# A four-layer graph network on eight cores: own instruction orders for each kind of graph, and ScalarE takes two more sets of layer-norm statistics

## What was changed

The shared order of `gat_step` is split. PE, ACT, DVE and POOL each get an own order for the steps of layer 0 (`first_layer_step`), for the last step but one of layer 3 (`last_step`), and PE and ACT also one for the last step (`end_step`). The orders of `first`, `gat_to_att`, `att_step`, `att_to_gat` and `first_after_att` are permuted as well, and ACT's `exp_gd` is cut into its six instructions, so that they can be placed one by one. (3, 1) and (3, 2) are added to `STATS_BY_SCALAR`: ACT now takes their statistics, and DVE's `normalise_rows` returns at once for them. The arithmetic is otherwise the same, and so is the number of instructions apart from these statistics. Core of the diff:

```diff
-        STATS_BY_SCALAR = ((0, 0), (2, 0), (2, 1), (2, 2), (2, 3), (3, 0))
+        STATS_BY_SCALAR = ((0, 0), (2, 0), (2, 1), (2, 2), (2, 3), (3, 0), (3, 1), (3, 2))
...
         def mean_on_scalar(graph):
+            if not by_scalar(graph):
+                return
+            nc.scalar.wait_ge(shift_ready.sem, shift_ready.at(graph.prev()))
             nc.scalar.wait_ge(y_ready.sem, y_ready.at(graph))
             for t in range(NT):
-                last = nc.scalar.activation(passed[:, t, :], y[:, t, :], ACT.Identity, scale=-1.0 / C,
+                last = nc.scalar.activation(passed[:, t, :], y_of(graph)[:, t, :], ACT.Identity, scale=-1.0 / C,
...
-        def pipeline(eng, layer, first, step, last):
+        def pipeline(eng, layer, first, step, last_but_one, last):
             first(graph(layer, 0))
-            for s in range(1, B - 1):
+            for s in range(1, B - 2):
                 step(graph(layer, s))
+            last_but_one(graph(layer, B - 2))
             last(graph(layer, B - 1))
...
# ACT: the last step of layer 3, which was gat_step
+                def end_step(g):
+                    b, older = g.prev(), g.prev().prev()
+                    mean_on_scalar(older)
+                    gate_scale(g)
+                    nc.scalar.activation(kept[:, :, :], x[:, g.s], ACT.Copy, bias=1.0).then_inc(end_plus_ready, 1)
+                    squares_on_scalar(older)
+                    exp_z(b)
+                    exp_end(0)
+                    normalise_apply(older)
+                    exp_end(1)
+                    mean_on_scalar(b)
+                    squares_on_scalar(b)
...
# DVE: gat_step
                     done = b if exists(b) and is_att(b) else older if is_gat(b) and is_gat(older) else None
+                    if done and not by_scalar(done):
+                        normalise_rows(done)
...
-                    if done and not by_scalar(done):
-                        normalise_rows(done)
...
# DVE: end_step
                     weigh_half(b, 1)
+                    weights(g, 1)
                     invert_sums(b)
-                    weights(g, 1)
...
                     weights(g, 5)
+                    normalise_rows(older)
+                    elu(b)
+                    dve.wait_ge(z_ready.sem, z_ready.at(b))
+                    weigh_half(g, 0)
+                    invert_half(0)
+                    divide_half(0)
+                    add_eps(older)
                     weights(g, 6)
                     weights(g, 7)
-                    dve.wait_ge(z_ready.sem, z_ready.at(b))
-                    weigh_half(g, 0)
+                    elu_half(0)
                     weights(g, 8)
-                    elu(b)
-                    invert_half(0)
                     weights(g, 9)
                     weights(g, 10)
-                    divide_half(0)
-                    normalise_rows(older)
-                    add_eps(older)
                     weights(g, 11)
-                    elu_half(0)
                     weigh_half(g, 1)
+                    normalise_shift(older)
                     invert_half(1)
-                    normalise_shift(older)
                     divide_half(1)
                     normalise_rows(b)
                     elu_half(1)
...
# PE: gat_step, the middle of it
+                    sum_head(g, 2)
+                    sum_head(g, 3)
+                    broadcast_pair(g, 3)
                     if exists(n):
                         gate_part(n, 0, 1)
                     if exists(n):
+                        relative_scores(n)
+                    sum_head(g, 4)
+                    if exists(n):
                         gate_part(n, 0, 2)
...
# POOL: first
-                        prepare_score_matrices(pool)
+                        pool.wait_ge(ident_loaded, 16)
                         nc.gpsimd.tensor_copy(pick_sd, sd_of).then_inc(picks_ready, 1)
...
+                        prepare_score_matrices(pool)
```

More of the change, by code:

```diff
@@ L305, in squares_on_scalar @@
         def squares_on_scalar(graph):
+            if not by_scalar(graph):
+                return
             nc.scalar.wait_ge(mean_by_scalar, stats_count(graph))
             for t in range(NT):
-                last = nc.scalar.activation(passed[:, t, :], y[:, t, :], ACT.Square, bias=minus_mean[:, t:t + 1],
+                last = nc.scalar.activation(passed[:, t, :], y_of(graph)[:, t, :], ACT.Square, bias=minus_mean[:, t:t + 1],
                                             accum_out=sum_squares[:, t:t + 1])
@@ new lines, in gat_step, with first_layer_step @@
+                    sum_head(g, 9)
+                    sum_head(g, 10)
+                    sum_head(g, 11)
+                def first_layer_step(g):
+                    n, ahead = g.next(), g.next().next()
+                    project_ahead, queries_ahead = exists(ahead) and is_gat(ahead), exists(ahead) and is_att(ahead)
+                    begun = g.layer == 0 and g.begins_layer()
+                    if not begun:
+                        broadcast_pair(g, 1)
+                    if not begun:
+                        broadcast_pair(g, 2)
+                    if exists(n):
+                        bias_values(n)
+                    if exists(n):
+                        transpose_th(n)
+                    start_half(g, 0)
+                    sum_head(g, 0)
+                    sum_head(g, 1)
+                    if exists(n):
+                        scores(n)
+                        gate_part(n, 0, 0)
+                    broadcast_pair(g, 3)
+                    sum_head(g, 2)
@@ L1094, in gat_to_att @@
                     n, ahead = g.next(), g.next().next()
[L1095 to L1111, removed]
+                    broadcast_pair(g, 1)
+                    project_k(n, (0,))
+                    project_k(n, (1,))
+                    project_k(n, (2,))
+                    start_half(g, 0)
+                    sum_head(g, 0)
+                    sum_head(g, 1)
+                    sum_head(g, 2)
+                    broadcast_pair(g, 2)
+                    project_bias()
+                    sum_head(g, 3)
+                    sum_head(g, 4)
+                    broadcast_pair(g, 3)
+                    broadcast_pair(g, 4)
+                    sum_head(g, 5)
+                    pe.wait_ge(bias_kept, 1)
+                    transpose_x(ahead)
+                    project_v(n, 0, 0)
+                    project_v(n, 0, 1)
+                    start_half(g, 1)
+                    sum_head(g, 6)
+                    project_v(n, 0, 2)
+                    project_v(n, 1, 0)
+                    broadcast_pair(g, 5)
+                    sum_head(g, 7)
+                    sum_head(g, 8)
+                    sum_head(g, 9)
+                    project_v(n, 1, 1)
+                    project_v(n, 1, 2)
+                    sum_head(g, 10)
+                    sum_head(g, 11)
                     score_pair(n, 0)
@@ L1386, in gat_step, with last_step @@
                         add_one(g)
+                def last_step(g):
+                    n, b, ahead = g.next(), g.prev(), g.next().next()
+                    older, project_ahead = b.prev(), exists(ahead) and is_gat(ahead)
+                    done = is_gat(b) and is_gat(older) and by_scalar(older)
+                    if exists(n):
+                        keep_h(n)
+                        keep_thT(n)
+                        seed_gate(n)
+                    if done:
+                        mean_on_scalar(older)
+                    if exists(ahead):
+                        split_hi(ahead)
+                    if exists(n):
+                        keep_sd_hi(n)
+                        if n.layer == 0:
+                            negate_adj(n)
+                    if is_gat(b):
+                        exp_z(b)
+                    if done:
+                        squares_on_scalar(older)
+                    if exists(n):
+                        exp_d(n)
+                    if exists(n):
+                        keep_above(n)
+                    if exists(n):
+                        exp_g(n)
+                    if exists(n):
+                        scale_d(n)
+                    if project_ahead:
+                        tanh_h(ahead)
+                    elif exists(ahead):
+                        keep_q_hi(ahead)
+                    if exists(n):
+                        exp_above(n)
+                    if not exists(n):
+                        gate_scale(g)
+                        nc.scalar.activation(kept[:, :, :], x[:, g.s], ACT.Copy, bias=1.0).then_inc(end_plus_ready, 1)
+                    if exists(n):
+                        keep_minus_d(n)
+                    if not exists(n):
+                        exp_end(0)
+                    if exists(n):
+                        gate_scale(g)
+                    else:
+                        exp_end(1)
+                    if exists(n):
+                        gate_tanh(n)
```

(108 more changed lines are left out.)

515 lines of the change are left out of this document (393 added, 122 removed).

## What the kernel has to compute

```python
for layer in (gat0, att1, gat2, gat3):            # x: 32 graphs, 256 nodes, 384 features
    x = layernorm(x + layer(x, adj))              # no weights in the norm, eps 1e-5

def gat(x):                                       # 12 heads of 32
    h = einsum('bnd,ade->bane', x, W); th = tanh(h)
    a = leaky_relu(th @ w_src + swap(th @ w_dst), 0.2)
    a = softmax(where(adj, a, -999.0))
    f = elu(concat_heads(a @ h + b))
    gate = sigmoid(x @ H_w.T + H_b)
    return gate * f + (1 - gate) * x

def att(x):                                       # 6 heads of 64
    q, k, v = heads(x @ Wq + bq), heads(x @ Wk + bk), heads(x @ Wv + bv)
    p = softmax(q @ k.T / 8 + where(adj, 0, -9e15))
    return concat_heads(p @ v) @ Wf + bf
```

## The kernel as it stood

| before | |
|---|---|
| time, median of 3 | 337.27 us (336.8 to 337.8) |
| the profiled execution's own time | 339.34 us |
| its span, slowest core (core 0) | 337.6 us; the eight cores 331.4 to 337.6 us |
| busy: PE / DVE / ACT / POOL | 290.3 / 283.3 / 221.0 / 195.0 us |
| mean granted clock of TensorE, core 0 | 0.955 |
| two DVE instructions of a head's weights, L1597 | 288 of 471 ns, 118.6 us |
| POOL L327 waits for DVE L322 | 56.5 us in total |

### Its profile

One profiled execution on the slowest core, in us unless ns is written; L12 is line 12 of the kernel. 1 busy time (PEld: TensorE's weight loads), 2 busy tenths in 40 slices (PEclk: granted clock), 3 DMA queues, 4 the chain that ended last, 5 costly groups with the idle time before them and its releaser, 6 DMA issues.

```text
span 337.6 us, 8327 instructions; the slowest of 8 cores (331.4 to 337.6 us)
## 1 busy us (share of the span) xinstructions
PE 290.3 (86%) x3206; PEld 220.6 (65%) x3206; DVE 283.3 (84%) x724; ACT 221.0 (65%) x417; POOL 195.0 (58%) x157
## 2 busy tenths in 40 slices
PE   4778989988969989999989998998999999995630
PEld 4645768767757768687767675776777767773520
DVE  0435798998996777797788798899999999999985
ACT  2357597895355868857666766578696969694222
POOL 4217796999550606041050607489959595959892
PEclk9999999999987999999999999999999999999755
DMA  7468004020200000000000000000000000001003
GB/s 162 126 175 293 3 5 138 2 72 0 73 2 0 3 2 1 2 2 2 0 3 1 2 2 2 0 3 2 2 1 2 3 3 0 2 8 42 2 0 140
DMA packets 9271, 10.82 MB, mean 32 GB/s; under 512 B 2954, under 2 KB 9104, under 8 KB 9232
## 3 DMA queue, kind: packets, MB, share of 16 engines
q1 hardware_dynamic: 8128, 8.72, 8.7%
q10 hardware_dynamic: 1104, 1.57, 1.8%
HBM read 8.72 MB, written 1.57 MB: 30 GB/s over the span
## 4 chain that ended last, share of the span: by engine, by line
PE 34%; DVE 22%; issue 15%; POOL 14%; ACT 11%; DMA 3%; POOLq 0%; DVEq 0%; SPq 0%; ACTq 0%
DVE buf_a L1597 7%; PE ps_h L885 5%; PE ps_h L767 3%; POOL buf_d L2023 3%; POOL buf_b L2064 3%; PE ps_t L263 3%; POOL buf_g L2051 3%; DMA x<-in_x 3%; PE ps_o L808 3%; PE ps_t L743 3%; DVE probsT L1722 2%; POOL y L2031 2%; PE ps_o L798 2%; PE ps_b L945 2%; POOL buf_d L2016 2%
## 5 line engine op out<-in xcount | busy, mean ns | idle before, releaser
L1597 DVE SCALAR_TENSOR_TENSOR buf_a<-ps_b,minus_d,maskT 128x256 f16<-128x256 f32 x288 | 118.6, 471 | 5.6 <-PE ps_o L808 2.7
L808 PE MATMUL ps_o<-buf_b,buf_a 128*128 128x66 f16 x1152 | 51.3, 196 | 4.5 <-DVE buf_a L1597 4.3
L808 PEld LDWEIGHTS ps_o<-buf_b,buf_a 128*128 128x128 f16 x1152 | 46.9, 99 | 9.6 <-DVE buf_a L1597 5.9
L327 POOL TENSOR_TENSOR rstd<-var_eps,minus_half 128x2 f32<-128x2 f32 x15 | 10.8, 717 | 68.7 <-DVE var_eps L322 56.5
L2043 POOL TENSOR_TENSOR h_sb<-h_sb,D 128x768 f32<-128x768 f32 x12 | 21.0, 1749 | 37.3 <-ACT b_node L1284 37.3
L255 PE MATMUL ps_h<-w_hi,x_hi 128*128 128x384 f16 x96 | 31.4, 327 | 3.1 <-DVE x_lo L1567 2.4
L257 PE MATMUL ps_h<-w_hi,x_lo 128*128 128x384 f16 x96 | 31.3, 326 | 0.0
L256 PE MATMUL ps_h<-w_lo,x_hi 128*128 128x384 f16 x96 | 31.3, 326 | 0.0
L781 PE MATMUL ps_b<-s_parts,pick 128*128 128x256 f16 x144 | 27.8, 276 | 3.8 <-DVE buf_a L1597 3.8
L1413 ACT ACTIVATE probs<-masked,neg_max 128x256 f32<-128x256 f32 x48 | 21.3, 499 | 10.8 <-DVE neg_max L1716 10.2
L2016 POOL TENSOR_TENSOR buf_d<-buf_d,x_plus 128x768 f32<-128x768 f32 x10 | 18.2, 1819 | 16.3 <-DVE buf_d L1638 16.3
(11 more groups left out here) (170 smaller groups left out, 819.8 us busy)
## 6 DMA issues: line engine op xcount, KB each, us to landing
out_x<-x SPq DMA_DIRECT2D x8, 192.0 KB, 1.9
x<-in_x SPq DMA_DIRECT2D x3, 384.0 KB, 8.8
w_stage<-in_L_gnn_W SPq DMA_DIRECT2D x2, 576.0 KB, 3.8
w_stage<-in_L_gnn_H_w SPq DMA_DIRECT2D x2, 576.0 KB, 3.9
w_stage<-in_L_gnn_W ACTq DMA_DIRECT2D x3, 192.0 KB, 6.4
w_stage<-in_L_gnn_H_w ACTq DMA_DIRECT2D x1, 576.0 KB, 11.4
w_stage<-in_L_gnn_Wq SPq DMA_DIRECT2D x1, 576.0 KB, 5.8
w_stage<-in_L_gnn_Wk SPq DMA_DIRECT2D x1, 576.0 KB, 8.3
```

What stands on the lines that cost most here:

```text
L808: last = nc.tensor.matmul(sums[:, t, h % HALF].rearrange("p r e -> p (r e)"), w_att[:, h % NW, m, t * P:(t + 1) * P], vals[g.p][:, r, m, h ...
L1597: last = nc.vector.scalar_tensor_tensor(w_att[:, h % NW, m], ps_b[:, h // 2 % 2, h % 2 * N:(h % 2 + 1) * N], minus_d[:, g.p, m, h:h + 1], ...
```

## A guess before measuring

The prediction took DVE and PE together to bound the steady steps of layers 2 and 3, and DVE the ending. It summed 337.3 - 1 - 2 - 0.4 to about 334.0 us, range 328.5 to 339.0.

## Measured

The kernel now needs 1.1% more time.

The changed kernel takes 341.28 us (median of 4, 341.01 to 341.60) against 337.41 us for the kernel before: 1.0114 times, with a 95% interval of 1.0098 to 1.0130. It is slower, by 1.1%. In a few runs of this study the cores of one die ran at a granted clock near 0.80 and took some 30 us longer; the ratios leave these runs out, the times in us are medians over all runs. The profiled execution took 341.6 us, its slowest core (core 1) 339.8 us, the eight cores 336.9 to 339.8 us.

The account below looks back on a forecast made before the run.

Parts of the forecast that it names:

- The ending, 1.9 us saved and 1.5 us given back: Last two graphs: two 0.93 us statistics pairs leave DVE's chain, saving 1.9 us; waiting on ACT returns 1.5, leaving 0.4.
- The way to a slower kernel that was named: Last step: ScalarE's wait for the older residual delays gate, GpSimd's tail and last eps; end near 339.5 us; slower 0.24.
- For the first of the two this is hidden: Statistics of the last two whole graphs: ACT's 2.4 us for the first graph was claimed to add no time.
- About 1 us from 90 us of steady steps bound by VectorE and TensorE: Steady steps of layers 2 and 3: reordering can return at most the idle 0.57 us in 30, so about 1 us.
- About 2 us from the start, the change of layers and attention: Idle gaps at the start, the change from layer 0 to attention and the attention steps: new orders return about 2 us.

## Review

### Why the prediction was wrong

The prediction was 334.0 us, faster, with a range of 328.5 to 339.0; the kernel took 341.28 us, slower than the 337.41 us before and beyond the range.

**The main cause.** The slowdown comes from VectorE's new order of the last step. It puts elu of the graph before last, the read-out and division of the last graph's first half, and the older graph's eps in front of the weights of heads 6 to 11. There they meet two delays that the old order did not give them. Elu's input is not ready, and VectorE stands for 1.58 us; and elu, the division, eps and the first half's elu run beside GpSimd instructions and take 6.75 us instead of 2.48. VectorE runs its instructions in the order of the program, so the heads behind them start later, and TensorE's sums of these heads with them. With VectorE's old order of that step alone put back, and everything else new, the kernel took 336.22 us (0.9971 of the kernel before) instead of 341.28 us (1.0114): 1.43% of 337.4 us, 4.8 us, come back. All such differences here are taken from the ratios. Elu's place is between a third and a little over half of it: moved back alone it returned 2.7 us, and moved ahead alone in the old order it cost 1.7 us. The rest is not split further by a run. With elu moved back, VectorE stood for 1.65 us for TensorE's sums ahead of the read-out instead, but the weights of the last graph ended only 0.5 us later than with the old order, counted from those of the graph before. Another 1.8 us was lost behind them, where the older graph's shift, moved ahead of the second half's division, took 1.75 us beside GpSimd instead of 0.10.

**The statistics on ScalarE cost much only in that order.** Taking them back alone gave 1.0022, 3.1 us returned. Elu then neither stood for ScalarE nor ran beside GpSimd (0.93 us instead of 2.53), as ScalarE made its input earlier and VectorE's own statistics stood in front of it. With VectorE's old order the statistics cost nothing that the times separate (0.9971 with them, 0.9959 without them and with TensorE's and ScalarE's old last step); the traces show 13.1 against 12.2 us from the last weights to the end.

Point by point:

- *The ending, 1.9 us saved and 1.5 us given back.* This is the step that failed: measured, the ending became 7.1 us longer (42.7 against 35.6 us from the last graph's exponentials to the end), 5.5 us of it between the last weights of the graph before last and those of the last graph. The two pairs of statistics did leave the chain, and ScalarE's 2.3 us ahead of the last eps did come in their place, much as the prediction said. What it put at nothing is VectorE's order of the last step, which stood in the diff: it priced the statistics as if only their place changed. Four instructions of that step, elu, the division, eps and the first half's elu, took 2.53 + 0.98 + 1.76 + 1.48 = 6.75 us on the slowest core, where they had taken 0.95 + 0.55 + 0.44 + 0.54 = 2.48 us, and 1.58 us of standing came on top.
- *The way to a slower kernel that was named*, ScalarE's mean standing in front of the gate so that GpSimd starts late, with an end near 339.5 us: it happened (GpSimd stood for 2.77 us until ScalarE had made the residual plus one, and the last eps began at 333.31 us instead of 331.05), but it was not the main cause. With the gate and the exponential put first again the kernel took 339.46 us, 1.7 us less.
- *"For the first of the two this is hidden"*: in this kernel it was not. The statistics of (3, 1) delayed the exponential that elu waited for, which is that 1.58 us. With VectorE's old order, and the statistics still on ScalarE, elu waited for nothing.
- *About 1 us from 90 us of steady steps bound by VectorE and TensorE:* from the weights of (2, 1) to the scores of (3, 3) the lead went from 3.64 to 3.46 us, so nothing came.
- *About 2 us from the start, the change of layers and attention:* the lead at the scores of the last graph was 3.46 us, near the 1 + 2 us that were forecast upstream, but that is luck, as it came from another place: 1.30 us by the scores of (0, 3), then a loss to 0.93 us behind by the end of attention, then 4.4 us on the way into layer 2.

What stays open: with the whole last step and the statistics back the kernel reached 336.13 us, and its ending was still 1.8 us longer than before the change. In the trace two VectorE instructions beside GpSimd have that size, a two-column shift of 1.30 us instead of 0.16 ahead of the last step and a division of 2.32 us instead of 1.68 in it; this was read, not tried.

### What to carry to other kernels

On an engine that works in order, an instruction that waits for another engine, or is held by one that runs beside it, belongs behind the work that is free to run; here the same instructions cost 4.8 us for standing in front of six heads instead of among them. So a new order is checked against what the other engines do at that moment, and not only against what is ready. Before work is moved off a busy engine, ask what that engine will do while it waits for the result: here statistics that took 1.01 us on VectorE filled a gap in front of elu, and without them VectorE stood for 1.58 us. And busy time is not work: compare the length of one instruction with the same instruction elsewhere in the trace before calling an engine full.

### What the runs showed of the hardware

VectorE instructions that run beside a GpSimd instruction can take its remaining time on top of their own, and the profile counts that as busy. Elu on 128x768 took 0.95 us with GpSimd at rest, and 2.53, 2.52 and 2.10 us in the three kernels where GpSimd's subtraction was running (the changed one, the one with only elu moved ahead in the old order, and the one with ScalarE's gate and exponential first); in the changed kernel the subtraction ended at 316.15 us and elu 0.82 us later. Eps, two columns, took 0.15 to 0.17 us, and 1.76 us beside a product of GpSimd. The statistics instruction, which reads one SBUF tile, took 1.01 us for two with the subtraction running beside it, in the kernel with the statistics back on VectorE, the same as in the kernel before. It works the other way as well: in that same kernel VectorE's division of 2.46 us had begun first, and GpSimd's product took 2.53 us instead of 1.82.

The Trainium skill's page "SBUF — State Buffer", section "Who interferes with whom", says that a VectorE instruction with two SBUF inputs and a GpSimd instruction that reads SBUF exclude each other, whichever begins first, and that one with a single SBUF input outside the two-port modes does not contend. The traces agree for elu (two inputs, 2.53 against 0.95 us) and for the statistics (one input, 1.01 us either way). Eps has one input too and was held (1.76 against 0.15 us); no run here shows whether it counts among the two-port modes.
